# Softmax statistics of a graph layer taken in a pass over padded tiles instead of in edge order

## The chip, the cores and the metric

The kernel runs as one program on 1 core of one Trainium2 chip. The time is device microseconds of that core for the whole program; lower is better. Engine names in the profile: PE is TensorE (PEld its weight loads), DVE is VectorE, ACT is ScalarE, POOL is GpSimd, SP is SyncE, which here only issues DMAs.

## The reference, cut to what matters

A graph of N = 12,500 nodes with 128 features and E = 212,500 edges (random, both ways, plus a loop at each node), sorted by target `dst`. Four layers follow each other, each with a residual and a layer norm. The change is in the statistics of the first one:

```
h     = (x @ W).reshape(n, 8, 16)
s_src = (h * src_attn).sum(-1);  s_dst = (h * dst_attn).sum(-1)
coef  = leaky_relu(s_src[src] + s_dst[dst], 0.2)      # edges x 8 heads
m     = segment_max(coef, dst)
s     = segment_sum(exp(coef - m[dst]), dst)          # m, s: the statistics, nodes x 8
v     = exp(coef - m[dst]) / s[dst]
out   = segment_sum(h[dst] * v, src)
```

The layers after it are an attention over `src` segments, a GATv2 layer over `dst` segments and a filter layer (`dst` segments).

## The kernel before, in words

The program is a list of stages in `build`. A stage ends with all engines, then a barrier; nothing of the next stage runs before it. Inside a stage each engine runs its own stream and semaphores order them.

Two edge orders exist. In *edge order* the edges are cut into T = 1664 tiles of 128, 16 chunks of 104 tiles, with no regard to where a node's edges start. In *padded tiles* each block of 128 nodes gets tiles of its own: TP = 1760 tiles, 440 steps of STEP = 4, 110 groups of CHUNKS = 16 tiles. `m.NT` = 98 blocks of 128 nodes; node stages take them in 14 turns of NB = 7.

The stages up to the first layer's sums:

- `count_edges` twice (by target, then by source): 104 turns of two halves, each with two one-hot comparisons on DVE (`hot_hi`, 8 x 98 wide, and `hot_lo`, 8 x 128 wide) and 8 matmuls that add them to a histogram over blocks and lanes; then a chain of small DVE operations for the first and last rank of each node and a compact numbering of the nodes that have edges (`compact`).
- `n0` (a `node_stage`): h, s_src, s_dst of 7 blocks a turn. ACT stores h and s_dst into `t_gat` and s_src into `t_ssrc`; POOL also scatters s_dst with 7 indirect DMAs into `c_sdst`, by compact number. DVE's next turn starts in `results_free`, which waits for both.
- `natural_rows`, `padded_tiles` twice, `tile_windows` (for each tile of the edge order the compact number of its first node), `sort_by_src`, `padded_slots`, `src_run_slots`.
- `e0` (`edge_scores`): 1664 indirect gathers of s_src rows (128 rows of 8 numbers each) on POOL; the s_dst rows come in as a window of `c_sdst` and are spread by a one-hot matmul. Scores of all edges end in one SBUF tensor of 128 partitions x 13312.
- `m0` (`run_maxima`): four scans of 13312 columns and one more for the sums, with chunk ends carried through HBM.
- `s0` (`totals_by_rank`): 104 turns that turn these back and store them by rank.
- `n1` (a `node_stage` with `fetch`): 98 indirect gathers by last rank, and the statistics stored into `t_gat`.
- `s1` (`gat_sums`): the pass over padded tiles by source which gathers `t_gat` rows of 152 numbers and adds messages. POOL issues 4 gathers a step, up to RING = 8 steps ahead.

The later passes `s2`, `s3` (`soft_pass`) and `s4` (`filter_pass`) have the same skeleton; `s2` and `s3` also take the running softmax maximum of a group of 16 tiles in a chain that goes through all engines: scores turned by PE, copied by ACT, two scans on DVE (`tops`), a matmul of tile ends, two short scans (`chain_tiles`), a matmul back, six operations (`weigh`), Exp on ACT, three transposes, a copy of the shares on ACT. The messages of the group are added LAG = 5 steps later.

In `s1` SP lets the place rows of a group (the input of the one-hot tests) go only when the gathers of the group before have landed:

```
for n in range(SLOTS):
    hold(sp, gathered[nxt * SLOTS + n], turn * (16 * STEP), spare)
```

## Time and profile before

| what | value |
|---|---|
| median of 3 timed runs | 18956.35 us (18956.27 to 18969.03) |
| profiled execution, its own time | 18936.73 us |
| its span, first to last instruction | 18934.9 us |
| busy share of the span: PE, DVE, POOL, ACT | 60%, 57%, 55%, 17% |
| mean granted TensorE clock | 0.709 of full speed |
| instructions | 332,792 |

The span is 1.8 us shorter than the execution's own time. Shares of the whole span mix stages with different limits, so they have to be read by stage: each stage has a start, a last instruction and an engine whose idle time is only that between its own instructions.

### The profile page before, as it was taken

What the parts mean: (1) busy time and instruction counts of PE and PEld (TensorE: products, weight loads), DVE (VectorE), ACT (ScalarE), POOL (GpSimd) and SP (SyncE); (2) the same over time, 40 slices, a digit from 0 to 9 for tenths busy, and PEclk for the clock granted to TensorE, in tenths of its full rate; (3) what the DMA queues carried; (4) which work ended last, traced back from release to release, by engine and by line L of the source; (5) the groups of instructions that cost most, each with busy time, mean ns of one, the idle gap of its engine ahead of it and who ended that gap; (6) DMA issues with size and microseconds to landing.
All of it is one profiled execution on the core that took longest, in us unless ns stands there. A gap on an engine that the chain in (4) does not pass through costs nothing. (4 is left out here: it accounts for less than half of the span.)

```text
span 18934.9 us, 332792 instructions
## 1 busy us (share of the span) xinstructions
PE 11277.1 (60%) x74859; PEld 9527.6 (50%) x74860; DVE 10715.0 (57%) x34120; ACT 3238.1 (17%) x9305; POOL 10342.8 (55%) x10587
## 2 busy tenths in 40 slices
PE   4413666634555426666637777732788872677773
PEld 4313555533555315666536666622666661455553
DVE  9925888852222345555556666656666665555544
ACT  0001111110000011111102222200222221233331
POOL 0023666645777517777616666601777760577770
PEclk9955666655555555555569999955999995788885
DMA  0032000002111133333424444411333332344441
GB/s 7 6 79 76 8 8 8 8 8 43 8 8 8 6 46 88 90 91 90 79 72 125 126 126 126 123 32 36 76 78 77 77 75 49 87 97 97 97 92 33
DMA packets 1856472, 1165.86 MB, mean 62 GB/s; under 512 B 1042902, under 2 KB 1707998, under 8 KB 1854564
## 3 DMA queue, kind: packets, MB, share of 16 engines
q0 software_dynamic: 394784, 615.62, 14.8%
q1 hardware_dynamic: 1010340, 432.85, 9.8%
q10 hardware_dynamic: 451232, 116.06, 2.6%
q8 instruction: 47, 0.77, 0.0%
q14 instruction: 69, 0.57, 0.0%
HBM read 1061.88 MB, written 147.77 MB: 64 GB/s over the span
## 5 line engine op out<-in xcount | busy, mean ns | idle before, releaser
L1498 POOL DMA_INDIRECT s_rows<-t_xl,s_rec x1760 | 1732.9, 985 | 1550.9 <-DMA s_rec<-src_slots 810.5
L1498 POOL DMA_INDIRECT s_rows<-t_kv,s_rec x1760 | 1711.7, 973 | 1272.8 <-issue 515.4
L2071 POOL DMA_INDIRECT s_rows<-t_h,s_idx x1760 | 1717.8, 976 | 1106.9 <-DMA s_idx<-src_slots 571.1
L846 POOL DMA_INDIRECT rec_by_src<-sort_rec_out,sort_pos_i x1664 | 1684.8, 1012 | 1076.3 <-issue 513.2
L1874 POOL DMA_INDIRECT s_rows<-t_gat,s_rec x1760 | 1721.6, 978 | 566.5 <-issue 535.3
L1050 POOL DMA_INDIRECT e_got_rows<-t_ssrc,e_rec x1664 | 1571.1, 944 | 818.5 <-issue 458.3
L1776 DVE TENSOR_TENSOR acc<-acc,ps 128x136 f32 (+1 forms) x3520 | 1050.6, 298 | 672.9 <-PE ps L1661 206.0
L1661 PE MATMUL ps<-s_msg,s_sel 128*128 128x136 f32 (+1 forms) x7040 | 1085.0, 298 | 372.6 <-DVE acc L1776 139.2
L1598 PE MATMUL ps<-s_hot,own 128*128 128x128 bf16 x10560 | 1247.1, 231 | 0.1
L1661 PEld LDWEIGHTS ps<-s_msg,s_sel 128*128 128x128 f32 x7040 | 913.1, 193 | 483.3 <-issue 293.5
L1108 PE MATMUL ps<-e_win,e_onehot 128*128 128x8 f32 x3328 | 754.0, 356 | 538.2 <-DVE e_onehot L1146 538.1
L1108 PEld LDWEIGHTS ps<-e_win,e_onehot 128*128 128x128 f32 x3328 | 745.9, 329 | 652.9 <-issue 646.1
L1598 PEld LDWEIGHTS ps<-s_hot,own 128*128 x10560 | 967.5, 101 | 184.3 <-issue 0.7
L1638 PE MATMUL ps<-s_edge,s_block 128*128 128x128 f32 x7040 | 1042.9, 294 | 0.0
L2449 PE MATMUL ps<-ident,n_y 128*128 128x128 f32 x588 | 144.3, 421 | 1497.0 <-DVEq L2374 1497.0
L1914 PE MATMUL ps<-s_own,s_hot 128*128 x5280 | 576.8, 183 | 698.4 <-DVE s_hot L1953 697.8
L2190 DVE TENSOR_TENSOR acc<-acc,ps 128x128 f32 x1760 | 504.9, 287 | 769.7 <-PE ps L2153 556.9
L1784 DVE TENSOR_TENSOR s_edge<-ps,s_edge 128x512 f32<-128x512 f32 x880 | 602.2, 684 | 594.2 <-ACT s_edge L1519 310.8
L1933 PE MATMUL ps<-s_msg,s_sel 128*128 128x128 f32 x3520 | 893.0, 435 | 76.0 <-issue 46.2
L913 PE MATMUL ps<-next_rank,sort_hiT 98*128 98x128 f32 x3328 | 774.7, 406 | 267.7 <-ACT sort_hiT L864 267.4
L1638 PEld LDWEIGHTS ps<-s_edge,s_block 128*128 128x128 f32 x7040 | 918.5, 203 | 11.2
L2118 PE MATMUL ps<-s_attr,s_w 50*128 50x512 f32 x880 | 609.0, 778 | 528.1 <-DMA s_attr<-attr_rows 502.6
(424 smaller groups left out, 26118.2 us busy)
## 6 DMA issues: line engine op xcount, KB each, us to landing
s_place<-place_rows SPq DMA_DIRECT2D x1760, 128.0 KB
s_attr<-attr_rows SPq DMA_DIRECT2D x1760, 25.0 KB
attr_rows<-in_edge_attr ACTq DMA_DIRECT2D x16, 2600.0 KB
tile_rec<-rec_rows SPq DMA_DIRECT2D x1792, 2.0 KB
s_rows<-t_gat,s_rec POOLq DMA_INDIRECT x1760
s_rows<-t_kv,s_rec POOLq DMA_INDIRECT x1760
s_flags<-flag_rows SPq DMA_DIRECT2D x220, 128.0 KB
s_rows<-t_xl,s_rec POOLq DMA_INDIRECT x1760
```

Of the source, the lines that this page charges most:

```text
L846: pool.indirect_dma_start(out=m.rec_by_src, out_offset=bass.IndirectOffsetOnAxis(ap=pos_i[:, t:t + 1], axis=0), in_=rec_out[:, t, :], in_o ...
L913: ins = pe.matmul(ps[:, 6 + b % 2, t * P:(t + 1) * P], hiT[0:NT, b % 2, t * P:(t + 1) * P], next_rank[0:NT, :], start=True, stop=True)
L1050: pool.indirect_dma_start(out=got_rows[:, b, t, :], out_offset=None, in_=table, in_offset=bass.IndirectOffsetOnAxis(ap=rec[:, b, t, other: ...
L1108: ins = pe.matmul(ps[:, 3 + b % 2, t * own_width:(t + 1) * own_width], onehot[:, b % 2, t, :], win[:, b, t, 0:own_width], start=True, stop ...
L1498: pool.indirect_dma_start(out=rows[:, i, t, :], out_offset=None, in_=table, in_offset=bass.IndirectOffsetOnAxis(ap=other, axis=0)).then_in ...
L1598: ins = pe.matmul(out, own3[:, bass.ds(at[t], 1), n, :].rearrange("p o c -> p (o c)"), hot[:, slot % 2, t, :], start=attn and n == 0, stop ...
L1638: ins = pe.matmul(scores, block[:, (CHUNKS - 1 - j) * H:(CHUNKS - 1 - j) * H + P], edge[:, i % 2, t * P:(t + 1) * P], start=j == 0, stop=j ...
L1661: ins = pe.matmul(sums(t), sel[:, slot, t, :], msg[:, slot % 2, t, :], start=True, stop=True)
L1776: dve.tensor_tensor(spot, spot, sums(t), ALU.add).then_inc(added, 1)
L1874: pool.indirect_dma_start(out=rows[:, i, t, :], out_offset=None, in_=m.t_gat, in_offset=bass.IndirectOffsetOnAxis(ap=rec[:, i // SLOTS, (i ...
L1933: ins = pe.matmul(ps[:, 5 + i % 2, t * P:(t + 1) * P], sel[:, i % 2, t, :], msg[:, i % 2, t, :], start=True, stop=True)
L2071: pool.indirect_dma_start(out=rows[:, i, t, :], out_offset=None, in_=m.t_h3, in_offset=bass.IndirectOffsetOnAxis(ap=idx[:, i // SLOTS, (i ...
```

## The change

The statistics are taken in a pass over the padded tiles by target, `gat_stats`, which replaces `e0`, `m0` and `s0`; its accumulator holds per node 8 sums and 8 maxima. `gat_totals` replaces `n1`: four DVE operations over all 98 blocks and one store of 12,544 rows of 64 bytes. With that the compact numbering, `c_sdst` with its 98 scatters, and `tile_windows` go; `count_edges` by target becomes `count_windows`, which counts edges for blocks of 128 nodes only (one one-hot comparison of 784 columns a half turn, 8 matmuls with one column); `count_edges` by source loses the operations after its ranks; the node stages after a pass no longer compute `v.mask`, and `n4` takes it from the sums. The code of `tops`, `chain_tiles` and `weigh` in `gat_stats` is that of `soft_pass` for GATv2; `find` is the one-hot test of 512 columns as in `gat_sums`.

```diff
-    count_edges(m, BY_DST, next_rank)
+    count_windows(m, BY_DST)
    count_edges(m, BY_SRC, next_rank)
...
-               turned_in=a["xT"], buffers=[("h", D), ("ssrc", H), ("sdst", H + 1)],
-               stores=[(m.t_ssrc, 0, H, "ssrc"), (m.t_gat, 0, D, "h"), (m.t_gat, D, D + H, "sdst")],
-               scatters=[(m.c_sdst, BY_DST, "sdst")])
+               turned_in=a["xT"], buffers=[("h", D), ("ssrc", H), ("sdst", H)],
+               stores=[(m.t_ssrc, 0, H, "ssrc"), (m.t_gat, 0, D, "h"), (m.t_gat, D, D + H, "sdst")])
...
-    tile_windows(m, BY_DST, m.by_dst())
...
-    edge_scores(m, m.by_dst(), BY_DST, m.t_ssrc, H, m.c_sdst, "e0", scores, maxima, gat_score)
-    run_maxima(m, "m0", scores, maxima, totals=True)
-    totals_by_rank(m, "s0", scores, maxima)
...
-    node_stage(m, "n1", stats, [], fetch=BY_DST, cols=slice(D, RW), features=a["x"],
-               buffers=[("stat", 2 * H), ("none", 1)], stores=[(m.t_gat, D + H, D + 3 * H, "stat")])
...
+    gat_stats(m, "s0", acc_of(2 * H))
+    gat_totals(m, "n1", acc_of(2 * H))
     gat_sums(m, "s1", acc_of(D))
...
-                        ch.link(dve.tensor_tensor(v.mask[:], m.last_rank[:, BY_DST, at], m.first_rank[:, BY_DST, at],
-                                                  ALU.is_ge))
...
-        link(dve.tensor_scalar(v.small[:, 0, :], v.mask[:], -LOW, LOW, ALU.mult, ALU.add))
+        link(dve.tensor_scalar(v.small[:, 0, :], v.sums[:, :, D], 0.5, LOW, ALU.is_lt, ALU.mult))
...
+def count_windows(m, which):
...
+                ch.link(dve.tensor_scalar(hi_i[:], rec[:, :, field], 7, None, ALU.logical_shift_right))
+                ch.link(dve.tensor_copy(hi[:], hi_i[:]))
+                dve.sem_inc(hots_used, 2)
+                with dve.Fori(0, turns) as c:
+                    for k in range(2):
+                        dve.wait_ge(hots_used, c * 2 + k + 1)
+                        dve.tensor_tensor(hot_hi[:, k], across(m.column[:, 0:NT], U),
+                                          wide(hi[:, bass.ds(c * (2 * U) + k * U, U)], NT), ALU.is_equal
+                                          ).then_inc(hots_ready, 1)
+                dve.wait_ge(counted, 1)
+                dve.tensor_copy(m.win_cnt[0:NT, which, 0:1], ps[0:NT, 0, 0:1]).then_inc(total_ready, 1)
+                dve.wait_ge(ahead_ready, 1)
+                ch.link(dve.tensor_copy(m.win_cnt[0:NT, which, 1:2], ps[0:NT, 1, 0:1]))
...
+                        pe.wait_ge(hots_ready, c * 2 + k + 1)
+                        for u in range(U):
+                            ins = pe.matmul(ps[0:NT, 0, 0:1], hot_hi[:, k, u, :], one16[:], start=False, stop=False)
+                        ins.then_inc(hots_used, 1)
...
+def gat_stats(m, name, acc):
...
+                sp.dma_start(left[:], m.t_gat.rearrange("(t p) c -> p t c", p=P)[:, :, D:D + H]).then_inc(const_in, 16)
+                sp.dma_start(win[:], m.tile_win[BY_DST].rearrange("t c -> c t")).then_inc(const_in, 16)
+                def group_in(q, par):
+                    sp.dma_start(idx[:, par, :], m.src_slots[:, bass.ds(q * CHUNKS, CHUNKS)]).then_inc(idx_in[par], 16)
+                def step(g, k, i, has):
+                    b, par, q = i % SLOTS, i // SLOTS, g * 2 + i // SLOTS
+                    if isinstance(k, int) and k == 0:
+                        group_in(0, 0)
+                    if b == 0 and has(k, SLOTS):
+                        nxt, turn = 1 - par, g + par
+                        if not (isinstance(turn, int) and turn == 0):
+                            for n in range(SLOTS):
+                                hold(sp, gathered[nxt * SLOTS + n], turn * (16 * STEP), spare)
+                        group_in(q + 1, nxt)
+                    until_then(sp, hot_ready, k - SLOTS + 1, spare)
+                    sp.dma_start(place[:, b, :],
+                                 m.place_rows[BY_DST][bass.ds(k * STEP, STEP), :].rearrange("t e -> (t e)").unsqueeze(0)
+                                 .to_broadcast([P, STEP * P])).then_inc(place_in[b], 16)
+                    if b == SLOTS - 1:
+                        until_then(sp, mark_ready, q - 1, spare)
+                        at = bass.ds(q * CHUNKS, CHUNKS)
+                        sp.dma_start(flags[:, par].rearrange("p k e -> p (k e)"),
+                                     m.flag_rows[BY_DST][at, :].unsqueeze(1).to_broadcast([CHUNKS, H, 4 * P])
+                                     ).then_inc(flags_in[par], 16)
+                        sp.dma_start(opened[:, par], m.open_tiles[BY_DST][:, at].unsqueeze(0)
+                                     .to_broadcast([H, 2, CHUNKS])).then_inc(flags_in[par], 16)
+                pipeline(sp, K, RING, 0, step)
...
+                    until_then(pool, lifted, k - RING + 1, spare)
+                    for t in range(STEP):
+                        at = (i % SLOTS) * STEP + t
+                        pool.indirect_dma_start(
+                            out=rows[:, i, t, :], out_offset=None, in_=m.t_ssrc,
+                            in_offset=bass.IndirectOffsetOnAxis(ap=idx[:, i // SLOTS, at:at + 1], axis=0)
+                        ).then_inc(gathered[i], 16)
+                pipeline(pool, K, RING, 0, step)
...
+                def expand(k, b):
+                    at = tile_values(m, pe, win[0:1, bass.ds(k * STEP, STEP)], NT - 1)
+                    pe.wait_ge(hot_ready, k + 1)
+                    until(pe, lifted, k - 1)
+                    for t in range(STEP):
+                        for n in range(3):
+                            ins = pe.matmul(ps[:, b % 2, t * H:(t + 1) * H], hot[:, b % 2, t, :],
+                                            own3[:, bass.ds(at[t], 1), n, :].rearrange("p o c -> p (o c)"),
+                                            start=n == 0, stop=n == 2)
+                    ins.then_inc(expanded, 1)
+                    until(pe, selected, k)
+                    for t in range(STEP):
+                        ins = pe.transpose(part[:, t * P:(t + 1) * P], hot[:, b % 2, t, :], m.ident16[:])
+                    ins.then_inc(turned, 1)
+                def step(g, k, i, has):
+                    if isinstance(k, int) and k == 0:
+                        expand(0, 0)
+                    q, par = g * 2 + i // SLOTS - 1, (i // SLOTS + 1) % 2
+                    if i % SLOTS == 0 and has(k, -SLOTS):
+                        pe.wait_ge(leaked, (q + 1) * SLOTS)
+                        until(pe, score_kept, q)
+                        pe.transpose(scores, dots[:, par].rearrange("p t h -> p (t h)"), m.ident[:]
+                                     ).then_inc(dots_turned, 1)
+                    if has(k, 1):
+                        expand(k + 1, i + 1)
+                    if i % SLOTS == 0 and has(k, -SLOTS):
+                        pe.wait_ge(ends_ready, q + 1)
+                        pe.matmul(link_ps, of_head[:], ends[:].rearrange("p a j -> p (a j)"), start=True, stop=True
+                                  ).then_inc(linked, 1)
+                    if i % SLOTS == 1 and has(k, -SLOTS - 1):
+                        pe.wait_ge(weighed, (q + 1) * 2)
+                        until(pe, weights_ready, q)
+                        until(pe, faded, q)
+                        pe.wait_ge(mark_ready, q + 1)
+                        pe.transpose(ps[:, 4, P:2 * P], mark[:], m.ident[:])
+                        pe.transpose(ps[:, 4, 0:P], share[:], m.ident[:])
+                        pe.transpose(fades_ps, fade[:], m.ident[0:H, 0:H]).then_inc(weights_turned, 1)
+                    if i % SLOTS == 0 and has(k, -SLOTS):
+                        pe.wait_ge(links_ready, q + 1)
+                        pe.matmul(back_ps, to_head[:],
+                                  links[:, par, :].rearrange("h (a c) -> h a c", a=2)[:, :, 0:CHUNKS],
+                                  start=True, stop=True).then_inc(back, 1)
+                    if has(k, -LAG):
+                        c, slot = k - LAG, (i - LAG) % RING
+                        own, group = slot // SLOTS, g * 2 + slot // SLOTS - 2 * (i < LAG)
+                        pe.wait_ge(selected, c + 1)
+                        if slot % SLOTS == 0:
+                            pe.wait_ge(weights_ready, group + 1)
+                            pe.matmul(fade_ps, sel[:, slot, 0, :], fades[:, own, :], start=True, stop=True
+                                      ).then_inc(fading, 1)
+                        until(pe, added, (c - 1) * STEP)
+                        for t in range(STEP):
+                            ins = pe.matmul(sums(slot, t), sel[:, slot, t, :], shares[:, own, (slot % SLOTS) * STEP + t, :],
+                                            start=True, stop=True)
+                        ins.then_inc(summed, 1)
+                pipeline(pe, K, RING, LAG, step)
...
+                def lift(g, k, slot):
+                    c, b, now = coef[:, slot % 2], slot % SLOTS, g * 2 + slot // SLOTS
+                    dve.wait_ge(gathered[slot], (g + 1) * (16 * STEP))
+                    dve.wait_ge(expanded, k + 1)
+                    until(dve, leaked, k - 1)
+                    dve.tensor_tensor(c, rows[:, slot], ps[:, slot % 2, 0:STEP * H].rearrange("p (t h) -> p t h", h=H),
+                                      ALU.add).then_inc(lifted, 1)
+                    dve.wait_ge(lifted, k + 1)
+                    if b == 0:
+                        until(dve, dots_turned, now - 1)
+                    dve.scalar_tensor_tensor(dots[:, slot // SLOTS, b * STEP:(b + 1) * STEP, :], c, SLOPE, c, ALU.mult,
+                                             ALU.max).then_inc(leaked, 1)
...
+                def add(c, slot, at, group):
+                    dve.wait_ge(summed, c + 1)
+                    for t in range(STEP):
+                        spot = acc[:, bass.ds(at[t], 1), :].rearrange("p o c -> p (o c)")
+                        until(dve, added, c * STEP + t)
+                        if slot % SLOTS == 0 and t == 0:
+                            dve.wait_ge(fading, group + 1)
+                            dve.scalar_tensor_tensor(spot[:, 0:H], fade_ps, 1.0, spot[:, 0:H], ALU.add, ALU.mult
+                                                     ).then_inc(faded, 1)
+                            dve.wait_ge(faded, group + 1)
+                        dve.tensor_tensor(spot, spot, sums(slot, t), ALU.add).then_inc(added, 1)
+                def step(g, k, i, has):
+                    if isinstance(k, int) and k == 0:
+                        find(0, 0, 0)
+                        find(1, 1, 0)
+                    q, par = g * 2 + i // SLOTS - 1, (i // SLOTS + 1) % 2
+                    links_due = i % SLOTS == 0 and has(k, -SLOTS)
+                    if has(k, 2):
+                        find(k + 2, (i + 2) % RING, g + (i + 2) // RING)
+                    if links_due:
+                        tops(q, par, g - 1 + i // SLOTS)
+                    if has(k, 0):
+                        lift(g, k, i)
+                    if links_due:
+                        chain_tiles(q, par)
+                    if has(k, -LAG - 1):
+                        c, slot = k - LAG - 1, (i - LAG - 1) % RING
+                        at = tile_values(m, dve, win[0:1, bass.ds(c * STEP, STEP)], NT - 1)
+                        add(c, slot, at, g * 2 + slot // SLOTS - 2 * (i < LAG + 1))
+                    if links_due:
+                        weigh(q, par)
+                pipeline(dve, K, RING, LAG + 1, step)
+                dve.wait_ge(added, K * STEP)
...
+def gat_totals(m, name, acc):
...
+                ch.link(dve.tensor_scalar(none[:], acc[:, :, 0:H], 0.5, None, ALU.is_lt))
+                ch.link(dve.tensor_tensor(stat[:, :, 0:H], acc[:, :, 0:H], none[:], ALU.add))
+                ch.link(dve.reciprocal(stat[:, :, 0:H], stat[:, :, 0:H]))
+                dve.tensor_copy(stat[:, :, H:2 * H], acc[:, :, H:2 * H]).then_inc(ready, 1)
...
+                sp.dma_start(m.t_gat.rearrange("(t p) c -> p t c", p=P)[:, :, D + H:D + 3 * H], stat[:]
+                             ).then_inc(stored, 16)
+                sp.wait_ge(stored, 16)
...
```

## Rows read from the trace of the kernel before

**Rows 1.** Windows by stage: length, busy time (instructions) of PE, PEld, DVE, ACT, POOL.

```profile
3.70:448.40 444.70, 228.72 (x1673) 184.30 (x1673) 432.37 (x448) 0.00 (x0) 0.00 (x0) 1.00 0.01 4
892.70:1192.70 300.00, 46.95 (x196) 42.85 (x196) 81.95 (x112) 0.00 (x0) 94.02 (x98) 0.57 0.23 48
1325.50:1358.80 33.30, 0.00 (x0) 0.00 (x0) 0.17 (x1) 0.00 (x0) 12.32 (x13) 0.50 0.06 1
4413.00:6504.90 2091.90, 1212.30 (x5200) 1048.62 (x5200) 483.59 (x1664) 129.06 (x625) 1571.14 (x1664) 0.50 0.16 8
6504.90:7108.80 603.90, 138.44 (x502) 84.02 (x502) 295.32 (x441) 53.15 (x109) 92.48 (x98) 0.50 0.27 36
7108.80:9412.00 2303.20, 1535.07 (x10560) 1366.64 (x10560) 1215.62 (x4406) 339.20 (x881) 1721.63 (x1760) 0.50 0.39 89
```

**Rows 2.** Timeline of the counting loop: start, duration, instruction.

```profile
18.00 0.97 DVE L303 TENSOR_TENSOR count_hot_hi<-column,count_hi 128x784 bf16<-128x784 f32 x1
18.14 0.88 PEld L357 LDWEIGHTS ps<-count_hot_lo,count_hot_hi 128*98 128x98 bf16 x8 [13.73 <-DVE count_hot_lo L305]
...
20.02 0.97 DVE L303 TENSOR_TENSOR count_hot_hi<-column,count_hi 128x784 bf16<-128x784 f32 x1
```

**Rows 3.** Timeline of the end of the first counting stage, DVE.

```profile
438.65 0.23 DVE L314 TENSOR_SCALAR count_has<-count_hist 98x128 f32<-98x128 f32 x1
...
446.74 0.21 DVE L346 CAST last_index<-last_rank 128x98 int32<-128x98 f32 x1
```

**Rows 4.** Timeline of one block of node stage n0.

```profile
1000.41 0.17 DVE L221 TENSOR_SCALAR n_place<-compact_index 128x7 int32 x1 [10.74 <-DMA c_sdst<-n_sdst,n_place]
...
1018.50 0.96 POOL L2313 DMA_INDIRECT c_sdst<-n_sdst,n_place  x1 [0.30 <-issue]
...
1020.78 0.17 DVE L221 TENSOR_SCALAR n_place<-compact_index 128x7 int32 x1 [10.73 <-DMA c_sdst<-n_sdst,n_place]
```

**Rows 5.** Windows of 2 us after a block of n0; last columns clock, DMA share, GB/s.

```profile
1014.00:1016.00 2.00, 0.00 (x0) 0.00 (x0) 0.00 (x0) 0.00 (x0) 1.39 (x3) 0.50 0.97 175
1016.00:1018.00 2.00, 0.00 (x0) 0.00 (x0) 0.00 (x0) 0.00 (x0) 1.70 (x2) 0.50 0.04 5
```

**Rows 6.** Source lines of three gathers: ns min/median/max, first and last start.

```profile
L1050 POOL DMA_INDIRECT e_got_rows<-t_ssrc,e_rec x1664: 940/945/981, 4417.0 to 6494.2; - x185
...
L1874 POOL DMA_INDIRECT s_rows<-t_gat,s_rec x1760: 941/947/1464, 7118.9 to 9385.8; - x196
...
L1498 POOL DMA_INDIRECT s_rows<-t_xl,s_rec x1760: 939/945/1462, 13181.7 to 15654.1; - x196
```

**Rows 7.** Timeline of s1, gather and one-hot tests over one group.

```profile
8007.74 0.95 POOL L1874 DMA_INDIRECT s_rows<-t_gat,s_rec  x1 [0.30 <-issue]
...
8008.02 0.35 DVE L1953 TENSOR_SCALAR s_hot<-s_place,lane 128x512 bf16<-128x512 bf16 x1 [6.09 <-DMA s_place<-place_rows]
...
8017.61 0.35 DVE L1953 TENSOR_SCALAR s_hot<-s_place,lane 128x512 bf16<-128x512 bf16 x1
...
8028.42 0.35 DVE L1953 TENSOR_SCALAR s_hot<-s_place,lane 128x512 bf16<-128x512 bf16 x1 [6.08 <-DMA s_place<-place_rows]
```

**Rows 8.** Groups by form, PE in s1 and weight loads in e0.

```profile
L1933 PE MATMUL ps<-s_msg,s_sel 128*128 128x128 f32 x3120 | 791.8, 435 | 64.6 <-issue 38.7 <-DVE s_msg L1985 25.9
...
L1108 PEld LDWEIGHTS ps<-e_win,e_onehot 128*128 128x128 f32 x2722 | 610.1, 329 | 538.6 <-issue 538.6
```

**Rows 9.** Timeline of ACT in s3: first and last step of a group's chain.

```profile
13996.20 0.28 ACT L1550 ACTIVATE s_score<-ps 128x128 f32<-128x128 f32 x1
...
14006.73 0.20 ACT L1560 ACTIVATE s_fades<-ps 128x8 f32<-128x8 f32 x1
```

**Rows 10.** Tile n_stat, reciprocal; timeline of s1 after its table has landed.

```profile
L2568 DVE RECIPROCAL n_stat<-n_stat x14: 502/503/503, 6954.5 to 7101.3; 128x56 f32<-128x56 f32 x14
...
7121.80 0.57 DVE L1944 CAST s_own<-s_left 128x784 bf16<-128x784 f32 x1 [0.17 <-DVE acc L1941]
```

**Rows 11.** Tile n_mask in the node stages after a pass.

```profile
L2400 DVE TENSOR_TENSOR n_mask<-last_rank,first_rank x56: 165/167/168, 9419.0 to 18901.6; 128x7 f32 x48, 128x7 f32<-128x7 f32 x8
```

More of the change, by code:

```diff
@@ new lines, in count_windows @@
+def count_windows(m, which):
+    nc, T, NT, ps = m.nc, m.T, m.NT, m.ps
+    U = 8
+    field = 0 if which == BY_SRC else 1
+    with stage(m, f"countwin{which}") as s:
+        rec = s.sb("rec", [P, T, 2], I32)
+        hi_i = s.sb("hi_i", [P, T], I32)
+        hi = s.sb("hi", [P, T])
+        hot_hi = s.sb("hot_hi", [P, 2, U, NT], BF16)
+        zero, one16 = s.sb("zero", [P, P], BF16), s.sb("one16", [P, 1], BF16)
+        before = s.sb("before", [P, P])
+        rec_in, chain, consts_ready, hots_ready, hots_used, counted, total_ready, ahead_ready = (s.sem(n) for n in (
+            "rec_in", "chain", "consts_ready", "hots_ready", "hots_used", "counted", "total_ready", "ahead_ready"))
+        turns = T // (2 * U)
+        with nc.Block() as block:
@@ L401, in _ @@
[L401 to L412 removed]
+                sp.dma_start(rec[:].rearrange("p t c -> p (t c)"), m.args["rec_by_dst"]).then_inc(rec_in, 16)
@@ L414, in _ @@
             @block.vector
             def _(dve):
-                dve.wait_ge(gathered, 16 * len(cuts))
-                if whole:
-                    last = dve.tensor_scalar(start[:, 0:whole], start[:, 0:whole], float(NP - P), None, ALU.min)
-                if rest:
-                    last = dve.tensor_scalar(start[0:rest, whole:], start[0:rest, whole:], float(NP - P), None,
-                                             ALU.min)
-                last.then_inc(clamped, 1)
-def load_windows(m, sp, table, which, step, win, landed):
-    at = m.window_start[:, which, bass.ds(step * STEP, STEP)]
-    _, starts = m.nc.values_load_multi_w_load_instructions(
-        at, engines=(sp.engine,), min_val=0, max_val=m.NP - P,
-        skip_runtime_bounds_check_because="tile_windows clamps the starts")
-    for t in range(STEP):
-        sp.dma_start(win[:, t, :], table[bass.ds(starts[t], P), :]).then_inc(landed, 16)
+                ch = Chain(dve, chain)
@@ L2202, with node_stage @@
     pass
-def node_stage(m, name, steps, products, asks=(), fetch=None, cols=None, weights=(), rows=(), features=None,
-               turned_in=None, buffers=(), stores=(), also=(), scatters=(), acc=None):
+def node_stage(m, name, steps, products, asks=(), weights=(), rows=(), features=None,
+               turned_in=None, buffers=(), stores=(), also=(), acc=None):
     nc, NB, NI, F, ps = m.nc, m.NB, m.NI, m.F, m.ps
```

675 lines of the change are left out of this document (186 added, 489 removed).

## The prediction

> **What bounds the kernel now.** I read the page first; its shares name no bound (PE 60%, DVE 57%, POOL 55%), and the chain that ended last covers only the last node stage. Barriers cut the program, so the view that counts is the windows cut at the stages [rows 1]. It shows what the change touches: the first count 444.7 us, `n0` 300.0, `tile_windows` 33.3, `e0` 2091.9, and `m0`, `s0`, `n1` together 603.9. In all 3473.8 of 18934.9 us.
>
> What sets each length is read from the lines and the timelines. In the first count DVE is busy 432 of 445 us: a half turn takes 2.02 us, from the start of one `hot_hi` to the next [rows 2]. In `e0` no compute engine is near full; POOL issues 1664 gathers, first start 4417.0, last 6494.2 [rows 6], 2077.2 / 1663 = 1.249 us each, of which 0.945 is busy and 0.30 the fixed issue gap. `s1` is the nearest relative of the new pass: 1760 gathers from 7118.9 to 9385.8, 2266.9 / 1759 = 1.289 us each [rows 6], again without any wait but the issue gap [rows 7]. In `s1` DVE and PE run the four steps of a group in a burst, 9.59 us from the first to the fourth one-hot test, so 3.20 us a step, and then stand 6.08 us for the next place rows, which SP releases when POOL's gathers have landed [rows 7]. POOL is the bound, and a group there takes 20.6 us (16 x 1.289). `m0` is scans on DVE, with all other engines idle.
>
> **The new pass, `gat_stats`.** It removes `e0`, `m0`, `s0` and adds 1760 gathers, 96 more than `e0`. Rows of 8 numbers as in `e0`, but the skeleton of `s1`: place rows broadcast by SP, ring of 8. POOL's pace is then between 1.249 and 1.289 us. I take 1.289, that of `s1`, because the one-hot tests, the broadcasts and the loop body are its own: 1759 x 1.289 = 2267 us; by the other end 2197.
>
> The Trainium skill (SBUF — State Buffer, section "SBUF: two separate sides") has a rule against this part: VectorE in a two-port mode holds the port pair that GpSimd needs to write the descriptors of its DMAs. The trace does not confirm it for the bf16 one-hot test: a gather that starts at 8007.74 has the test at 8008.02 inside it and still takes 0.95 us [rows 7]. If each of the 440 tests held POOL for its 0.35 us, the pass would take 154 us more than by `e0`'s pace, so 2351; by the rows of `s1`, which has as many tests, it is 70 more.
>
> POOL stays the bound only if DVE and PE finish a group within 20.6 us. The four steps take 4 x 3.20 = 12.8 us in `s1` [rows 7], where PE runs back to back. The new steps have the same 12 expanding matmuls and 4 transposes; the last 8 matmuls move 16 columns for 128, and cost 610.1 us / 340 steps = 1.79 us a step (weight loads of the like matmuls in `e0`) where `s1` pays 791.8 / 390 = 2.03 [rows 8]. So 12.8 stays as a slightly high figure. On top comes the chain of a group. In `s3` it lasts from 13996.20 to 14006.93, 10.7 us [rows 9], part of it beside other work, since PE expands a step and DVE adds meanwhile. In the new pass it costs between nothing and the whole 10.7; I take half, 5.4, because in the order of `step` PE still has an expansion between its transpose and the link, and another before the three transposes, while it stands at the links, at Exp and at the shares. 12.8 + 5.4 = 18.2 us, less than 20.6, so the chain is hidden under POOL with 2.4 us to spare. If that cover goes, each microsecond a group costs 110 us. The granted clock is 0.50 in `s1` and 0.98 in `s3`; these 12.8 us are already those of the lower level, the chain is of the higher one.
>
> What queues behind the new waits: behind `tops` on DVE stand the lift of the step and the adds; POOL asks only for `lifted` of 7 steps before, so a stall of some us there does not reach it. SP asks for landed gathers and for tests four steps back.
>
> Around the gathers: `s1` starts its first gather 10.1 us after its stage begins (7108.8 to 7118.9), and the whole stage takes 2303.2 [rows 1, 6], 36 us more than its gathers. The new table load has as many rows of 32 bytes, the memset is shorter; the drain has one chain more and smaller messages. I take 36 again: 2303 us. Bounds 25 and 55 (`s3` needs some 36 us for its drain alone).
>
> **`gat_totals`.** Reciprocal costs 503 ns for 56 columns [rows 10], so 784 columns are 14 times that less the fixed part, about 5.3 us; three other operations about 0.9 each (a 784-column operation in `s1` takes 0.57 [rows 10]); then one store of 12,544 rows of 64 bytes. The like load of 12,544 rows in `s1` had landed within 12.6 us of its issue (it was used at 7121.80) [rows 10]. With barrier 8 + 14 + 1.5 = 23 us; bounds 12 and 45, since a store of such rows is not shown.
>
> So 2091.9 + 603.9 = 2695.8 us become 2303 + 23 = 2326: **-370 us**.
>
> **The first count.** A half turn keeps one test of 0.97 us and 8 matmuls whose weight loads take 0.88 [rows 2]. With two buffers, test, matmuls and two semaphore hops make a circle of about 2.1 us for two, 1.04 each; DVE alone would allow 0.89 (the second start after the first), and no overlap at all gives 1.95. 208 x (2.02 - 1.04) = 204 us. The setup loses a conversion and the low part, 3 us; of the tail, 8.3 us from 438.65 to 446.95 [rows 3], some 2 stay, and the wait for a store goes (1.5). Together **-215 us** (bounds 235 and 20). The second count loses about 6 of its tail: **-6**.
>
> **`n0`.** A block takes 20.37 us; the next starts when the last scatter, issued at 1018.50, has landed (1020.78) [rows 4]. The ACT stores are the other thing it waits for. They are not shown by themselves, but the DMA share is 0.97 until 1016 and 0.04 after [rows 5]: they land near 1016.3. So 4.5 us less a block, and 0.6 for the two operations for number and place. 13 x 5.1 = 66, and the tail behind the last block, which waits for seven scatters and their landing, shrinks by some 12: **-78 us**. Bounds: 8 (only the two operations) and 130 (no wait at all).
>
> **The rest.** `tile_windows` goes whole: **-33** [rows 1]. `v.mask` is one chained operation of 0.167 us with 0.03 behind it in 56 turns [rows 11]: **-11**. Constants and a barrier: -2.
>
> **Sum.** 370 + 215 + 6 + 78 + 33 + 11 + 2 = 715 us. From the profiled execution's 18936.7 that gives 18221.7; the median of the runs stands 19.6 above that execution, so a timed run should show **18241 us**. Stages behind `s1` are the same instructions and are costed at nothing.
>
> **The rivals.**
>
> *A. Gathers at the pace of `e0`* (1.249 us). For it: rows of 32 bytes, none of the 1.46 us gathers that `s1` has [rows 6], and no wide message multiply on DVE. Against: SP's broadcasts and the tests are there. 70 us less: 18171. By the skill's port rule named above the pace would be worse than `s1`'s, not better, if the tests are what holds POOL.
>
> *B. The chain of the group shows.* PE stands through all of it: 12.8 + 10.7 = 23.5 us a group, 2.9 over POOL's, 110 x 2.9 = 318 us: 18559. Half way lies `s3`, whose gathers go at (15654.1 - 13181.7) / 1759 = 1.406 us [rows 6]: 205 more, 18446. For it: `s3` does wait for its messages. Against: `s3` has two wide DVE operations, a second ACT copy and twice the PE work a step.
>
> *C. The other side: slower than before.* The one mechanism is the same chain at the lower clock. The point from which it decides is 715 / 110 = 6.5 us a group above 20.6, so 27.1 us. With PE's parts of the chain (I reckon 4 us of the 10.7) twice as long, it becomes 14.7, and with nothing hidden 12.8 + 14.7 = 27.5: 110 x 6.9 = 759, so 19000. Against: it needs every part exposed, and `e0` and `s1` show PE and DVE overlapping well at clock 0.50.
>
> *D. The other removals bring little*, the count because PE and DVE alternate (1.95 us), `n0` because the stores land as late as the scatters: 190 + 70 = 260 less, 18500. Against: rows 2 and 5.
>
> **How the numbers follow.** The forecast (18200 to 18320) has 0.57, A 0.20, B 0.13 (18320 to 18600), D 0.05, C 0.04, and 0.01 for no measurable change. The range, 18140 to 18400, holds the forecast, A, and the nearer half of B. A measurement tells about 0.2% (38 us) from no change here, so faster has 0.95, same 0.01, slower 0.04.
>
> **What would show it.** Right: 1760 gathers from `t_ssrc` with issue gaps of 0.30 only, 2200 to 2270 us from first to last start; DVE's one-hot test waiting for place rows once a group; a window of some 20 to 30 us for `gat_totals`; counting half turns of 1.0 to 1.1 us; blocks of `n0` of some 15 us. Wrong: POOL idle before gathers on a DVE lift; groups longer than 20.6 us; PE waiting for shares with no place wait left; a store in `gat_totals` of more than 40 us.

## The result and the profile after

The changed kernel takes 18209.47 us, median of 4 runs (18203.80 to 18225.80). The kernel before takes 18958.39, median of 4 (18956.27 to 18969.03). The ratio is 0.9605, 95% interval 0.9592 to 0.9619. The execution that was profiled took 18225.8 us, span 18224.0: 710.9 less than the profiled execution before.

The windows of the kernel after, cut at the stages that the change touches. They are, in order, the first count, `n0`, `gat_stats`, `gat_totals` and `s1`, and answer to [rows 1].

```profile
core 0: us, PE busy (x) PEld busy (x) DVE busy (x) ACT busy (x) POOL busy (x), PEclk, DMA share, GB/s
3.00:223.90 220.90, 172.46 (x1668) 154.71 (x1668) 197.37 (x215) 0.00 (x0) 0.00 (x0) 1.00 0.02 8
662.30:890.90 228.60, 46.88 (x196) 42.85 (x196) 77.13 (x84) 0.00 (x0) 0.00 (x0) 0.66 0.29 61
4097.70:6355.50 2257.80, 1593.69 (x11660) 1387.98 (x11660) 925.11 (x4852) 407.79 (x1101) 1689.89 (x1760) 0.50 0.21 36
6355.50:6377.50 22.00, 0.00 (x0) 0.00 (x0) 7.16 (x4) 0.00 (x0) 0.00 (x0) 0.50 0.69 37
6377.50:8683.90 2306.40, 1544.53 (x10560) 1369.14 (x10560) 1218.11 (x4406) 334.91 (x880) 1725.24 (x1760) 0.50 0.39 89
```

Three stages carry the change: 444.7 us become 220.9, 300.0 become 228.6, and the 2695.8 from `e0` to `n1` become 2257.8 + 22.0. In the new pass POOL is busy 1690 us; with the issue gap of 0.30 behind each of 1760 gathers that is 2218 of 2258.

The gathers of `gat_stats`, grouped by tile on POOL (first line: shortest, median and longest in ns, first and last start). They answer to [rows 6]:

```profile
L1692 POOL DMA_INDIRECT s_rows<-t_ssrc,s_idx x1760: 940/945/1525, 4108.3 to 6333.2; - x196
its engine sat idle before it (us, times) until:
  issue: 535.3, 1757
  DMA s_place<-place_rows: 321.7, 1
  DMA s_idx<-src_slots: 0.3, 1
  DVE s_coef L1838: 0.3, 1
```

(6333.2 - 4108.3) / 1759 = 1.265 us each, between `e0` (1.249) and `s1` (1.289). POOL waited for a DVE lift once, 0.3 us in all; the 321.7 lie ahead of the first gather, across earlier stages.

The timeline of DVE through one group of `gat_stats`, which answers to [rows 7]:

```profile
5003.52 0.35 DVE L1829 TENSOR_SCALAR s_hot<-s_place,lane 128x512 bf16<-128x512 bf16 x1 [8.18 <-DMA s_place<-place_rows]
...
5005.97 0.35 DVE L1829 TENSOR_SCALAR s_hot<-s_place,lane 128x512 bf16<-128x512 bf16 x1
...
5009.28 0.40 DVE L1850 TENSOR_TENSOR_SCAN s_top<-s_flags,s_score 128x128 f32<-128x128 bf16 x1
...
5014.17 0.27 DVE L1888 TENSOR_TENSOR s_share<-s_score,s_peak 128x128 f32<-128x128 f32 x1
...
5015.79 1.11 DVE L1903 TENSOR_TENSOR acc<-acc,ps 128x16 f32 x4 [0.56 <-issue]
5023.68 0.35 DVE L1829 TENSOR_SCALAR s_hot<-s_place,lane 128x512 bf16<-128x512 bf16 x1 [6.78 <-DMA s_place<-place_rows]
```

The burst of DVE is over 13.4 us after it begins, then DVE stands 6.8 us for the next place rows, which SP issues when the gathers have landed. Two tests in a row stand 2.45 us apart (5003.52, 5005.97), where `s1` has 3.20.

The counting loop (DVE's turns fold into one line) and the tail of the first count, timeline, for [rows 2, 3]:

```profile
115.81 4.97 DVE L345 TENSOR_TENSOR countwin_hot_hi<-column,countwin_hi 128x784 bf16<-128x784 f32 x5
115.94 0.74 PEld L362 LDWEIGHTS ps<-countwin_one,countwin_hot_hi 128*98 128x98 bf16 x8 [0.36 <-DVE countwin_hot_hi L345]
...
221.53 0.22 PE L364 MATMUL ps<-countwin_one,countwin_zero 128*98 128x1 bf16 x1
...
222.53 0.16 DVE L351 COPY win_cnt<-ps 98x1 f32<-98x1 f32 x1 [0.58 <-PE ps L366]
223.92 0.34 SPq L252 DMA_DIRECT2D count_rec<-in_rec_by_dst  x1
```

Five half turns in 4.97 us: 1.00 each on average. The folded line leaves out idle times under 0.15 us. Taken one by one, the tests start 0.90 and 1.10 us apart by turns (115.81, 116.91, 117.81, 118.91); DVE timeline, two narrow windows:

```profile
116.91 0.97 DVE L345 TENSOR_TENSOR countwin_hot_hi<-column,countwin_hi 128x784 bf16<-128x784 f32 x1
...
117.81 0.97 DVE L345 TENSOR_TENSOR countwin_hot_hi<-column,countwin_hi 128x784 bf16<-128x784 f32 x1
```

So DVE stands 0.13 us before every second test (it is busy 93.75 of the 100 us from 100 to 200). The tail is 2.4 us.

### The profile page after: what moved, and what is told of

It is laid out like the page before. It is cut to its first block and busy times, and to the rows that moved or that the text cites. A ratio compares the mean times of both kernels' runs of the same rounds, so it can differ in the third digit from the quotient of the medians.

```text
span 18224.0 us, 352773 instructions
## 1 busy us (share of the span) xinstructions
PE 11455.7 (63%) x80807; PEld 9749.3 (53%) x80808; DVE 10615.5 (58%) x36532; ACT 3457.3 (19%) x9673; POOL 10283.2 (56%) x10474
## 3 DMA queue, kind: packets, MB, share of 16 engines
q0 software_dynamic: 391168, 614.74, 15.4%
## 5 line engine op out<-in xcount | busy, mean ns | idle before, releaser
L1692 POOL DMA_INDIRECT s_rows<-t_ssrc,s_idx x1760 | 1689.9, 960 | 857.7 <-issue 535.3
L1515 PEld LDWEIGHTS ps<-s_own,s_hot 128*128 128x128 bf16 x5280 | 498.0, 109 | 871.3 <-issue 770.0
L2286 PEld LDWEIGHTS ps<-ident,n_y 128*128 128x128 f32 x588 | 112.0, 219 | 1516.3 <-DVEq L2250 1440.3
```

The lines of the kernel that those rows point to most:

```text
L1515: ins = pe.matmul(ps[:, b % 2, t * H:(t + 1) * H], hot[:, b % 2, t, :], own3[:, bass.ds(at[t], 1), n, :].rearrange("p o c -> p (o c)"), st ...
L1692: pool.indirect_dma_start(out=rows[:, i, t, :], out_offset=None, in_=m.t_ssrc, in_offset=bass.IndirectOffsetOnAxis(ap=idx[:, i // SLOTS, a ...
```

## The experiments

Each starts from the changed kernel and was timed once, except `n0_two_sets`. What an edit does is best read from the length of the stage it touches: the twelve profiles of the new kernel and its variants hold the same sort, and it took 2881.5 to 2910.2 us in them, so the total of a single execution is good to some 20 us only.

### The same kernel again

> The changed kernel once more, for its stages beside those of the first profile. If the 15 us that the untouched sort gained (2895.8 to 2910.7) and the 19 us of s2 (2547.3 to 2565.8) belong to single executions, they come out otherwise here; if they belong to the change, the sort shows 2911 and s2 2566 within 2 us again. gat_stats should keep 1760 gathers at 1.26 to 1.27 us.

18202.8 us, span 18201.0. The sort took 2890.6 (2910.2 in the first profile, 2895.4 before), `s2` 2557.7 (2565.8; 2547.3 before); `gat_stats` with `gat_totals` 2282.3, gathers 1.267 us each. The 15 us that the sort seemed to gain belong to one execution. For `s2` it is less plain: over the profiles with the new kernel it took 2551.6 to 2568.5, all above the one profile of before.

### What the pass has in hand under POOL's gathers

```diff
+                    for n in range(1):          # chain_3: range(3), each waiting for the one before
...
+                        dve.tensor_reduce(idle[:], across(m.column[:], 16), AX_X, ALU.add).then_inc(idled, 1)
                     dve.wait_ge(merged, 3 * q + 1)
                     dve.scalar_tensor_tensor(top[:], flags[:, par, 2, :], come[:, 0:1], peak[:], ALU.add, ALU.max
```

> One reduction of 128x2048 numbers to 128x16 on DVE in the middle of each group's chain (in weigh, ahead of top), reckoned at 2.5 us from the 1.09 us that 896 columns take. The prediction's theory: a group needs 18.0 us of PE and DVE and POOL gives it 20.2, so 2.2 us are hidden and 0 to 0.3 us a group show: 0 to 35 us. Rival (the chain is already on the path and makes the pace 1.265 in place of 1.249): 110 x 2.5 = 275 us more, and gaps before gathers that end on a DVE lift.

> The same reduction three times, one waiting for the other: 7.4 us a group. The prediction's theory: 7.4 - 2.2 = 5.2 us a group show, 570 us, with POOL waiting for lifts and no place wait left on DVE. Rival (the ring of 8 and the work of other steps hide far more than 2.2 us): under 200 us. Rival (no cover): 7.4 x 110 = 815 us.

One reduction took 2.28 us; `gat_stats` with `gat_totals` took 2290.0, 8 more than in `again`, with no wait of POOL on DVE beyond the issue gap. Three took 6.92 us a group; the two stages took 2488.5, 206 more, and the total was 18429.6, 227 more than `again`. POOL in `chain_3`, timeline:

```profile
5001.38 0.94 POOL L1693 DMA_INDIRECT s_rows<-t_ssrc,s_idx  x1 [0.30 <-issue]
5002.63 0.95 POOL L1693 DMA_INDIRECT s_rows<-t_ssrc,s_idx  x1 [0.30 <-issue]
5006.05 0.94 POOL L1693 DMA_INDIRECT s_rows<-t_ssrc,s_idx  x1 [2.46 <-DVE s_coef L1839]
```

Once a group POOL now waits for the lift behind the long chain: 108 times, 2.1 us on average, 2.46 in the row above. A group lasts 22.1 us (start of `s_top` to the next, mean of groups 15 to 90), 1.9 more than the 20.2 of the changed kernel: of 6.92 us, 5.0 were hidden, not 2.2. The prediction's cover was too small by more than half.

```diff
-                    for t in range(STEP):
+                    for t in range(STEP - 1):      # two_gathers: STEP - 2; the waits count as many
                         at = (i % SLOTS) * STEP + t
                         pool.indirect_dma_start(
...
+                ch.link(dve.memset(rows[:], 0.0))
```

The rows that are not gathered stay zero, so the statistics are not those of the reference.

> gat_stats issues only three of each step's four gathers (the rows of the fourth stay zero, so the statistics of those tiles are not the reference's). POOL then needs 12 x 1.25 to 1.265 = 15.1 us a group. If POOL alone sets the pace now and PE with DVE need 18.0 us, a group falls from 20.24 to 18.0: 110 x 2.2 = 245 us less, with POOL waiting for lifts. Rival (PE and DVE need no more than 15 us): 560 us less. Rival (something else, such as the place rows, sets 20.2): under 50 us less.

> gat_stats issues only two of each step's four gathers (the other rows stay zero, so the statistics of those tiles are not the reference's). POOL needs 8 x 1.27 = 10.2 us a group, so PE and DVE set the pace and their need is read directly. From chain_3 (a group of 21.8 us with 6.9 us added) I now reckon 14.9 us, where the prediction had 18.2: 110 x (20.3 - 14.9) = 595 us less than the changed kernel, about 100 less than with three gathers. The prediction's 18.2 would give 230 less, which three_gathers already speaks against. Rival (the chain costs nothing beside the steps, 4 x 2.4 = 9.6 us): a group of 10.2 to 11 us, over 1000 us less.

With three of four gathers `gat_stats` and `gat_totals` took 1755.8 us, 526 less than in `again`: 1.281 us a gather, 15.4 a group. That is near the rival's 560 and more than twice the 245 that a need of 18.0 us would have left. POOL waited for a DVE lift 31 times, 9.4 us in all, issue gaps included, and DVE waited for place rows in every group (1.5 us on average from 4500 to 5500), so POOL still set the pace. With two of four they took 1737.7, only 18 less again. The timeline of DVE in `two_gathers`, where POOL waits for lifts 632 us in all and DVE no longer for place rows:

```profile
5003.28 0.42 DVE L1853 TENSOR_TENSOR_SCAN s_top<-s_flags,s_score 128x128 f32<-128x128 bf16 x1 [1.32 <-ACT s_score L1718]
...
5008.02 0.27 DVE L1891 TENSOR_TENSOR s_share<-s_score,s_peak 128x128 f32<-128x128 f32 x1
...
5018.62 0.42 DVE L1853 TENSOR_TENSOR_SCAN s_top<-s_flags,s_score 128x128 f32<-128x128 bf16 x1 [0.97 <-ACT s_score L1718]
```

and PE there, the sums of the four steps (8 matmuls each) and its waits in the chain:

```profile
5000.81 1.83 PE L1803 MATMUL ps<-s_shares,s_sel 128*128 128x16 f32 x8
...
5004.45 0.28 PE L1775 MATMUL ps<-s_ends,s_of_head 128*8 128x32 f32 x2 [0.73 <-DVE s_ends L1859]
5005.13 0.63 PE L1789 MATMUL ps<-s_links,s_to_head 8*128 8x32 f32 x2 [0.41 <-DVE s_links L1869]
5005.69 1.89 PE L1803 MATMUL ps<-s_shares,s_sel 128*128 128x16 f32 x8
...
5009.11 0.48 PE L1783 MATMUL ps<-ident,s_mark 128*128 128x128 f32 x1 [0.78 <-ACT s_fade L1735]
...
5010.77 0.57 PE L1799 MATMUL ps<-s_fades,s_sel 128*128 128x8 f32 x2 [0.77 <-ACT s_fades L1727]
5011.20 1.87 PE L1803 MATMUL ps<-s_shares,s_sel 128*128 128x16 f32 x8
...
5013.60 1.83 PE L1803 MATMUL ps<-s_shares,s_sel 128*128 128x16 f32 x8
...
5015.98 1.83 PE L1803 MATMUL ps<-s_shares,s_sel 128*128 128x16 f32 x8
```

A group now lasts what the chain of PE, DVE and ACT needs without POOL: 5018.62 - 5003.28 = 15.3 us. Steps without the chain stand 2.38 us apart (5013.60, 5015.98), the two with it 4.88 and 5.51. So 4 x 2.38 = 9.5 us of steps, and 5.8 that the chain adds. The two methods agree: 15.3 + 6.92 = 22.2 against the 22.1 of `chain_3`. And the stage shows why the pass is where it should be: at 20.2 POOL alone counts, at 15.4 POOL and the others are nearly level, and fewer gathers bring next to nothing.

### What makes some gathers longer

```diff
+                    for n in range(2):
...
+                        dve.tensor_tensor(idle[:], across(m.column[:], 8), across(m.ident[:], 8), ALU.add
+                                          ).then_inc(idled, 1)
```

> In the same place two additions of two SBUF sources, 128x1024 f32 each, 2.5 us of DVE in all as in chain_1. If f32 operations with both sources in SBUF are what lengthens some gathers (126 of 1760 are over 0.965 us, 28 us in sum, most of them beside share and mark), many more gathers are long here: each of the two can hold one, 0.3 to 1.2 us a group, 30 to 130 us of gather time over chain_1. Rival (long gathers have another cause): gather durations as in chain_1 within 10 us.

The two additions took 1.22 us each, 2.45 a group, close to the 2.28 of `chain_1`; but the gathers of the pass span 2281.0 us from first to last start, against 2233.6 in `chain_1` and 2228.3 in `again`, still with no wait of POOL on DVE. 255 of them are over 0.965 us (177 in `chain_1`, 136 in `again`). One of them:

```profile
5027.30 0.94 POOL L1693 DMA_INDIRECT s_rows<-t_ssrc,s_idx  x1 [0.30 <-issue]
5027.95 2.48 DVE L1883 TENSOR_TENSOR s_idle<-column,ident 128x1024 f32<-128x1024 f32 x2
5028.55 1.44 POOL L1693 DMA_INDIRECT s_rows<-t_ssrc,s_idx  x1 [0.30 <-issue]
```

The gather that begins within such an addition takes 1.44 us in place of 0.94. Over all rows of the pass, 220 gathers begin within an addition, and what they take over 0.945 adds up to 44.6 us; 87 that an addition only reaches later have nothing. In `chain_3` 543 gathers begin within a reduction, and none of them takes over 0.965 us. So the length of DVE's work does nothing to a gather and its form does, if the gather begins under it: 220 additions cost 47 us, 0.22 each.

The ends show more than the mean. In the rows above the first addition ends at 5029.17 and the gather at 5029.99, 0.82 us later. Of the 220 gathers, 86 took over 0.965 us: they began 0.15 to 1.09 us before the end of their addition, and every one ended 0.81 to 0.83 us after that end. Of the other 134, 132 began within the last 0.15 us of an addition, and 2 in its first 0.01 us. A gather alone takes 0.945, so by these figures it runs 0.13 us before it needs what the addition holds, and then waits for the addition's end.

The Trainium skill (SBUF — State Buffer, section "SBUF: two separate sides") names, beside the two-port modes, DVE operations with two SBUF inputs as those that hold the shared ports against GpSimd, where the GpSimd operation reads SBUF itself (these gathers take their indices from `s_idx`), and has the loser wait for the whole instruction that came first. The trace agrees for the gather as the loser: its wait ends with the addition, and the 86 gathers that had been under way for 0.16 us or more when an addition began took 0.94 us as ever. For DVE as the loser nothing shows: 196 additions began while a gather was under way, and they took 1.22 us like the others (1.25 the longest). The mean is only 0.2 us beside an addition of 1.22 because most of the gathers began at its very end.

### The first count

```diff
-    count_windows(m, BY_DST)
+    count_edges(m, BY_DST, dst_rank)
```

> The first count is count_edges again (all else changed): by the windows it should cost 438.3 - 220.9 = 217 us more than the changed kernel and move nothing else. Rival (a part of the gain came from elsewhere): under 200 or over 235.

The stage took 438.6 us, 217.9 more than in `again` (220.7); the total was 18413.6, 210.9 more. Nothing else moved by more than it does by itself.

```diff
-                dve.sem_inc(hots_used, 2)
+                dve.sem_inc(hots_used, 1)
```

> DVE may only write a half turn's test once PE has finished the one before (one buffer in use in place of two). The prediction's rival D then shows: test 0.97, eight matmuls about 0.75 and two hops, 1.85 to 2.0 us a half turn, 180 to 210 us more than the changed kernel. If less than 100 us are added, two buffers hid less than the prediction had it.

428.6 us, 207.9 more than in `again`. The timeline of `one_ahead`:

```profile
101.26 0.98 DVE L345 TENSOR_TENSOR countwin_hot_hi<-column,countwin_hi 128x784 bf16<-128x784 f32 x1 [1.03 <-PE ps L362]
102.29 0.74 PEld L362 LDWEIGHTS ps<-countwin_one,countwin_hot_hi 128*98 128x98 bf16 x8 [1.26 <-DVE countwin_hot_hi L345]
...
103.26 0.98 DVE L345 TENSOR_TENSOR countwin_hot_hi<-column,countwin_hi 128x784 bf16<-128x784 f32 x1 [1.03 <-PE ps L362]
```

A half turn of 2.00 us: 0.98 for the test and 1.03 for PE's part with both hops. With two buffers two half turns fit into the same circle of 2.00, and that is what the changed kernel shows: each buffer's test comes back after 2.00 us (115.81 and 117.81, 116.91 and 118.91), with DVE idle 0.13 in between. So the circle sets 1.00, DVE alone would need 0.90 at most, and the second buffer is worth 208 us.

```diff
-                        dve.tensor_tensor(hot_hi[:, k], across(m.column[:, 0:NT], U),
-                                          wide(hi[:, bass.ds(c * (2 * U) + k * U, U)], NT), ALU.is_equal
+                        dve.tensor_tensor(hot_hi[:, k], across(column16[:, 0:NT], U),
+                                          wide(hi16[:, bass.ds(c * (2 * U) + k * U, U)], NT), ALU.is_equal
```

> Both counts compare bf16 numbers (hi, lo and the column numbers, all below 256) in place of f32. If the test on DVE sets the new half turn (its starts are 1.00 apart and it takes 0.97), the first count's half turn changes with the test: at half the time per element it falls to about PE's 0.74 plus a hop, 0.9 or less, and the second count's from 2.02 to about 1.1, some 190 us less there. If the circle of two buffers sets it, as the prediction had it, the first stays at 0.95 to 1.0 even with a shorter test. If bf16 with broadcast operands is no faster, nothing changes and the test stays at 0.97.

222.2 and 440.9 us for the two counts, 1.5 and 2.9 more than in `again`, which is about the added conversions. The two-source test with both inputs broadcast takes 0.97 us in bf16 as well, so this run shortened nothing and can't tell DVE's limit from the circle's; the starts 0.90 and 1.10 us apart do.

### What a block of `n0` waits for

```diff
     def start(v):
-        v.results_free()
         v.give()
         v.made()
+        v.results_free()
```

> In n0 the product is asked for before the wait for the stores of the block ahead. If the landing of the three ACT stores is what a block waits for (16.2 us a block where I reckoned 15.3), the product of 3.4 us and its hop are hidden: 13 x 3.5 = 45 us less. Rival (the load of n_yT lands last): nothing within 5 us.

`n0` took 191.0 us, 37 less than in `again`; the total was 18162.4, 40 less. The stores' landing, some 6.7 us behind the issue of the first store of a block (693.33 to 700.05 in the changed kernel), was what the product waited for. Now it starts 0.1 us behind the landing of its own load (issued at 703.75, landed at 707.31).

> n0 written out with two sets of n_yT, results and PSUM banks, so that loads, product and stores of neighbouring blocks overlap. If what n0 waits for is only the round trip of its own DMAs, DVE's 5.9 us a block set the pace: 14 x 6.1 + some 20 at the ends = 105 us for the stage in place of 228, and the kernel at 18085 us. Rival (the DMA queues themselves are full, 28 KB x 128 both ways a block): the stage at 150 us or more.

The core of the edit, with two of `n_yT`, `n_h` and the sums, and PSUM banks in pairs:

```diff
+                for g in range(NI):                                  # SP
+                    if g >= 2:
+                        sp.wait_ge(made, g - 1)
+                    sp.dma_start(yT[:, g % 2], a["xT"][:, g * NB * P:(g + 1) * NB * P]).then_inc(x_in[g % 2], 16)
...
+                    dve.wait_ge(made, g + 1)                         # DVE
+                    if g >= 2:
+                        dve.wait_ge(stored[g % 2], 48 * (g // 2))
```

`n0` took 98.4 us, 129.7 less than in `again`. Timed: 18066.12 us, median of 4 (18047.10 to 18074.28), ratio to the kernel before 0.9538 (0.9522 to 0.9554), against 0.9605 for the changed kernel. Starts of the matmuls of neighbouring blocks, first of the changed kernel, then of `n0_order`, then of `n0_two_sets` (timelines):

```profile
684.05 3.36 PE L2296 MATMUL ps<-n_w,n_yT 128*128 128x128 f32 x14 [12.84 <-DVEq L2250]
...
700.08 2.29 PE L2296 MATMUL ps<-n_w,n_yT 128*128 128x128 f32 x9 [12.66 <-DVEq L2250]
```

```profile
694.38 3.35 PE L2296 MATMUL ps<-n_w,n_yT 128*128 128x128 f32 x14 [9.69 <-DVEq L2250]
...
707.41 3.36 PE L2296 MATMUL ps<-n_w,n_yT 128*128 128x128 f32 x14 [9.67 <-DVEq L2250]
```

```profile
703.25 3.32 PE L418 MATMUL ps<-n_w,n_yT 128*128 128x128 f32 x14 [3.18 <-DVE n_h L441]
...
709.12 3.33 PE L418 MATMUL ps<-n_w,n_yT 128*128 128x128 f32 x14 [2.55 <-DVE n_h L441]
```

16.0, 13.0 and 5.9 us a block. In the last DVE waits 0.7 us for transfers in the whole stage; they keep up.

## Why the prediction was right, term by term

The prediction had -715 us against the profiled execution, and -710.9 came. That closeness is partly luck: its terms were off by up to 46 us in both directions. The forecast of 18241 for the median was 31.5 above the 18209.5 that were measured. It had added 19.6 us because the median before stood that much above its profiled execution; this time the profiled execution was the slowest of the four, 16.3 above the median. Such a distance belongs to single executions, not to the program.

| term | predicted | measured |
|---|---|---|
| `e0`, `m0`, `s0`, `n1` to `gat_stats`, `gat_totals` | -370 | -416 |
| first count | -215 | -223.8 |
| second count | -6 | -6.0 |
| `n0` | -78 | -71.5 |
| from `natural_rows` to the sort (`tile_windows`, constants) | -35 | -30.8 |
| `v.mask` in `n2` to `n5` | -11 | +0.2 |
| sort, slots, `s1` to `s4`, the same code | 0 | +37.6 |

**The pass.** That POOL's gathers are its bound was right, and shown from both sides: less work for POOL shortens the pass, more for DVE hardly lengthens it until 5 us a group are added. The gather's price was taken from `s1` (1.289) and was 1.265: 1759 x 0.024 = 42 of the 46 us. Rival A asked for `e0`'s 1.249 and is half right. The base is 1.249 in all three passes, and `s1`'s price held two things besides. The first is one wait of 10.6 us near the end of the pass, which the reading "without any wait but the issue gap" passed over (POOL timeline of the kernel before):

```profile
9366.47 0.94 POOL L1874 DMA_INDIRECT s_rows<-t_gat,s_rec  x1 [10.58 <-DMA s_rec<-rec_by_src]
```

The second is longer gathers: over 0.945 us each, those of `s1` add up to 58.4 us, those of the new pass to 26.7. 10.6 + 31.7 is the 42. In `s1` of the kernel before 205 of the 218 gathers over 0.965 us lie beside the wide message multiply on two SBUF sources, an operation that the new pass doesn't have.

What the prediction read from [rows 7], that the bf16 test doesn't delay a gather, holds only for a gather that begins first, as the one at 8007.74 did. Of the 126 long gathers in the new pass 86 end 0.81 to 0.83 us after the end of a one-hot test, as behind the additions of `chain_copy`; some began in the two-source operations right ahead of it (`share`, `mark`), others in the test itself. The new pass, timeline:

```profile
5350.38 0.35 DVE L1829 TENSOR_SCALAR s_hot<-s_place,lane 128x512 bf16<-128x512 bf16 x1
...
5350.49 1.06 POOL L1692 DMA_INDIRECT s_rows<-t_ssrc,s_idx  x1 [0.30 <-issue]
```

The test ends at 5350.73, the gather at 5351.55. 29 gathers begin 0.15 to 0.30 us before the end of a test, and all of them are lengthened so, by 0.02 to 0.13 us, 1.9 us in sum; 29 that begin in its first 0.03 us are not. So the test does hold POOL, but it costs little: it is short, and only 71 of the 1760 gathers begin within it. The 154 us, reckoned with 0.35 us for each test, were far too high.

**The totals and the ends.** `gat_totals` took 22.0 us where 23 were forecast: 7.2 us of DVE (the reciprocal 5.05) and 12.5 from issue to landing of the store, then the barrier. The ends of the pass took 33 us for 36.

**The cover.** Here the working was wrong and the conclusion right. The step that failed is "So 12.8 stays as a slightly high figure": four steps cost 9.5 us, 2.38 each, not 3.20. `s1`'s steps are no measure for these, although PE's work in the two is nearly alike: DVE is busy 1218 us in `s1` and 925 here, 2.77 and 2.10 us a step. That DVE sets 3.20 in `s1` is not shown. The chain's share, 5.4 by halving, was measured at 5.8. Together 15.3 us a group, so 5.0 of cover where 2.4 was forecast. Rivals B and C priced the chain on top of the same 12.8; with 9.5 even the whole 10.7 of B comes to 20.2 and just fits under POOL. C needed the chain at 14.7 for the lower clock; the pass runs at a granted clock of 0.50 (1.2 GHz), and the chain shows 5.8.

**The first count.** Right in size: 1.00 us a half turn for 1.04, and `undo_count` gives back 218. Rival D's alternation, 1.95 us, is what `one_ahead` shows (2.00): it was avoided by the second buffer. The mechanism came out as forecast: the circle of the two buffers, 2.00 us where 2.1 was reckoned, sets the pace, and DVE alone would allow 0.90 at least (0.89 in the prediction), as every second pair of starts shows.

**`n0`.** Blocks went from 20.4 to 16.0 us where 15.3 were forecast; the stores land later than the fall of the DMA share at 1016 [rows 5] suggested. `n0_order` and `n0_two_sets` show that this was the turnaround of the block's own stores and load, and that 130 of the 228 us left could still be had.

**`v.mask`.** It was costed as exposed, and it lay in front of a wait. DVE at the head of a block of `n2` before, timeline:

```profile
9443.76 0.63 DVE L2399 COPY n_sums<-acc 128x896 f32 x1 [0.35 <-DVE n_kv L2477]
9444.55 0.17 DVE L2400 TENSOR_TENSOR n_mask<-last_rank,first_rank 128x7 f32 x1 [0.16 <-DVE n_sums L2399]
9450.62 1.09 DVE L2588 TENSOR_TENSOR n_x<-n_x,n_sums 128x896 f32<-128x896 f32 x1 [5.91 <-DMA t_kv<-n_kv]
```

and after:

```profile
8715.67 0.63 DVE L2268 COPY n_sums<-acc 128x896 f32 x1 [0.34 <-DVE n_kv L2314]
8722.59 1.09 DVE L2396 TENSOR_TENSOR n_x<-n_x,n_sums 128x896 f32<-128x896 f32 x1 [6.29 <-DMA t_kv<-n_kv]
```

The operation went and the wait for the store grew by as much: 6.29 for 5.91. A block from `n_sums` to `n_x` takes 6.9 us in both.

**What stays open.** `s2` was 4 to 21 us longer in every profile of the new kernels than in the one of before; with one execution on that side it can't be told from chance. The sort's 15 us are chance. Why the bf16 test holds a gather, and an f32 reduction, which has one source as well, does not, these runs don't show.

## What to carry to other kernels

When a pass is bound by one engine's fixed pace, measure the others' need by taking work from that engine (fewer gathers) and by adding to the suspected chain; a figure borrowed from a sister pass gave less than half of the real cover. A pace taken as span over count can hold a single wait; look for it before the pace is carried over. Where some instructions of a kind are longer than the rest, look at when they end, not at their mean: here each of the 86 ended 0.82 us after the addition that held it. Before counting a removed operation as a gain, look at what its engine waits for next: in front of a DMA wait it is worth nothing. And a stage of equal blocks that stands for its own stores is worth a second set of buffers: here 130 of 228 us.

## What was not expected of the hardware

- A gather with one index for each of 128 partitions costs 0.945 us on POOL and a gap of 0.30, and DVE reductions with one f32 source do nothing to it. One that begins within a DVE operation on two f32 sources in SBUF, or within the bf16 one-hot test, ends 0.82 us after the end of that operation, or of the last where such operations follow each other without a gap (1.44 us in the row of `chain_copy`, 1.90 the longest there), unless it begins in its first 0.03 us or its last 0.13.
- A comparison of two broadcast operands on DVE takes as long in bf16 as in f32 (0.97 us for 784 columns).
- The reciprocal is the dear one of the 784-column operations: 5.05 us, where a copy takes 0.57.
- A store of 12,544 rows of 64 bytes, which no row before had shown, landed 12.5 us after its issue, like the load of as many rows in [rows 10].
